# First image's input stage: other PSUM banks, other engines, other load order, z gates moved into the scan

### Which function is being tuned?

```python
# block 1, per image: B=4 images, L=1024 pixels, DI=192 channels, N=16 states, K=4 directions
xh, z = split(gn(x) @ in_proj_w.T)             # 384 -> 192 + 192
xc = silu(depthwise_conv3x3(xh) + conv_b)      # u, also in column order, and both reversed
xs = stack(xc, xc_by_columns, and both flipped)
dts, Bs, Cs = split(einsum(xs, x_proj_w))      # ranks 24, 16, 16
dts = softplus(dts @ dt_projs_w + dt_projs_b)
h = h * exp(dt * A) + dt * u * B_t             # scan over 1024 pixels, for 16 states
y = sum_n(h * C_t) + D * u                     # the four directions are summed
x = x + (layernorm(y) * g + b) * silu(z) @ out_proj_w.T
# block 2: attention over the 1024 pixels, 12 heads, with rotary and relative positions
```

### Which lines change?

For the first image alone (f == 0): the pad, conv, z and bc products get PSUM banks of their own; caps, u gates, u copies, the b rows, the first two bf16 splits, the delta steps and delta*u move to VectorE; each TensorE job waits for its own load; the group norm's tiles are released one at a time; z sigmoids, caps and gates stand among the items of the first scan, and so do the loads of the C rows into BCS and of the second image's x. For the second image, the group norm's jobs stand two items later.

```diff
-PE_FIRST = {..., ("stats",): 4, ("xh", 0): 12, ("xh", 1): 12.5, ("xh", 2): 13, ...
+PE_FIRST = {..., ("stats",): 6, ("xh", 0): 14, ("xh", 1): 14.5, ("xh", 2): 15, ...
-DVE_FIRST = {..., ("stats", 0): 0, ("stats", 1): 1, ("stats", 2): 2, ("moments",): 2.5, ("var",): 6}
+DVE_FIRST = {..., ("stats", 0): 2, ("stats", 1): 3, ("stats", 2): 4, ("moments",): 4.5, ("var",): 8}
-ACT_FIRST = {..., ("rstd",): 8.2, ("norm", 0): 9, ("norm", 1): 10, ("norm", 2): 11, ("xh",): 15.5,
+ACT_FIRST = {..., ("rstd",): 10.2, ("norm", 0): 11, ("norm", 1): 12, ("norm", 2): 13, ("xh",): 17.5,
+PE_BEGIN = ([("stats",)] + [("xh", k) for k in range(CT)] + [("pad", k) for k in range(CT)]
+            + [("conv", m, j) for m in range(2) for j in range(9)]
+            + [("dts", 0), ("z", 0, 0), ("z", 0, 1), ("z", 0, 2), ("dts", 1), ("dts", 2), ("dt",),
+               ("bc", 0), ("bc", 1), ("bc", 2), ("z", 1, 0), ("z", 1, 1), ("z", 1, 2)])
+DVE_BEGIN = [("stats", 0), ("stats", 1), ("stats", 2), ("moments",), ("var",), ("columns",), ("cap", 0), ("u", 0),
+             ("ucopy", 0), ("ucopy", 1), ("cap", 1), ("u", 1), ("ucopy", 2), ("ucopy", 3), ("brows",), ("bchi",),
+             ("delta", 0), ("split",), ("bcmid",), ("delta", 1), ("delta", 2), ("times_u",)]
+ACT_BEGIN = ([("rstd",), ("norm", 0), ("norm", 1), ("norm", 2), ("xh",), ("pad",), ("a_neg",), ("acc", 0),
+              ("sig", 0, 0), ("sig", 0, 1), ("sig", 0, 2), ("acc", 1), ("sig", 1, 0), ("sig", 1, 1), ("sig", 1, 2),
+              ("z", 0), ("dts",)] + [("soft", step) for step in range(SOFT_STEPS)] + [("z", 1), ("bclo",)])
+ACT_ZERO = {("sig", 3, 0): 1.5, ("sig", 2, 0): 2, ("sig", 3, 1): 11, ("sig", 3, 2): 11.5, ("sig", 2, 1): 12,
+            ("sig", 2, 2): 12.5}
+POOL_ZERO = {("cap", 3): 5, ("cap", 2): 6, ("gate", 1): 16, ("gate", 0): 17}
+SP_ZERO = {("bcs",): 3, ("next_x", 0): 3.1, ("next_x", 1): 3.2, ("next_x", 2): 3.3, ("z_store",): 24}
...
+        def job_place(f, what, part=0):
+            if f:
+                return JOB
+            return {"pad": banks(2), "conv": (banks(4), banks(6))[part], "z": (banks(4), banks(6))[part],
+                    "bc": banks(2)}[what]
...
# SyncE: order of the first loads
+            load_mats({"group_mean": KEPT["group_mean"]}, mean_loaded)
+            load_mats({"w_in": SCAN_MATS["w_in"]}, w_in_loaded)
             for name in COLS:
                 sp.dma_start(COL[name][:, :], cols[name]).then_inc(columns.sem, 16)
-            load_mats({"group_mean": KEPT["group_mean"]}, columns)
-            load_mats({"w_in": SCAN_MATS["w_in"]}, first_mats)
...
-            for job in in_order(SP_FRONT):
-                front(0, *job)
+            front(0, "b_store")
...
# TensorE
                 elif what == "xh":
-                    if k == 0:
-                        pe.wait_ge(xn_normed.sem, xn_normed.at(f + 1))
+                    if k == 0 and f == 0:
+                        pe.wait_ge(w_in_loaded.sem, w_in_loaded.at(1))
+                    pe.wait_ge(xn_normed.sem, xn_normed.at(CT * f + k + 1))
...
-                    if j == 0 and m == 0:
+                    if j == 0 and f == 0:
+                        ready = (xh_saved, xp_saved)[m]
+                        pe.wait_ge(ready.sem, ready.at(1))
+                        pe.wait_ge(taps_loaded.sem, taps_loaded.at(2))
...
+                    if k == 0 and f == 0:
+                        pe.wait_ge(acc_saved.sem, acc_saved.at(part + 1))
...
+                    if f == 0 and which == 0:
+                        ready = u_ready if k else u_gated
+                        pe.wait_ge(first_mats.sem, first_mats.at(len(SCAN_MATS) - 1))
+                        pe.wait_ge(ready.sem, ready.at(1))
+                    elif f == 0 and k == 0:
+                        pe.wait_ge(xp_saved.sem, xp_saved.at(1))
...
-            pe.wait_ge(columns.sem, columns.at(N_COLUMNS))
-            pe.wait_ge(first_mats.sem, first_mats.at(len(SCAN_MATS)))
-            for job in in_order(PE_FRONT):
-                front(0, *job)
-            dt_product(0, 0)
+            for job in PE_BEGIN:
...
# VectorE: begin() does cap, u, ucopy, brows, bchi, bcmid, delta and times_u of the first image, as
# ScalarE's and GpSimd's functions did
+            def begin(what, *args):
...
+                elif what == "u":
+                    m, = args
+                    dve.wait_ge(sig_ready.sem, sig_ready.at(m + 1))
+                    dst, src = ((U01[:, 0, :], ACC[:, 0, :]), (ACC[:, 1, 0:HALF], ACC[:, 1, 0:HALF]))[m]
+                    dve.tensor_tensor(dst, src, sig_home(m), ALU.mult).then_inc(u_gated.sem, 1)
...
-            for job in in_order(DVE_FRONT):
-                front(0, *job)
+            for job in DVE_BEGIN:
+                begin(*job)
...
# ScalarE
-                    last = normalise(0, XN, k)
-                    if k == CT - 1:
-                        last.then_inc(xn_normed.sem, 1)
+                    normalise(0, XN, k).then_inc(xn_normed.sem, 1)
...
                     if f:
                         act.wait_ge(b_stored.sem, b_stored.at(2 * f))
+                        act.wait_ge(z_gated.sem, z_gated.at(2 * f))
                     act.activation(XH, JOB, ACT.Copy).then_inc(xh_saved.sem, 1)
...
+                    for job in due(ACT_ZERO, i) if b == 0 else ():
+                        front(0, *job)
...
# GpSimd
-            for job in in_order(POOL_FRONT):
-                front(0, *job)
-            for step in range(3):
-                delta(0, step)
-            times_u(0)
+            front(0, "rest")
...
+                    for job in due(POOL_ZERO, i) if b == 0 else ():
+                        front(0, *job)
```

More of the change, by code:

```diff
@@ L50 @@
             ("bc", 2): 74.5}
-PE_FIRST = {**PE_FRONT, ("stats",): 4, ("xh", 0): 12, ("xh", 1): 12.5, ("xh", 2): 13, ("pad", 0): 21, ("pad", 1): 21.5,
+PE_FIRST = {**PE_FRONT, ("stats",): 6, ("xh", 0): 14, ("xh", 1): 14.5, ("xh", 2): 15, ("pad", 0): 21, ("pad", 1): 21.5,
             ("pad", 2): 22}
@@ L71 @@
              ("ucopy", 3): 51, ("dts",): 73, ("brows",): 77, ("bchi",): 77.5, ("bcmid",): 80.5, ("bclo",): 87}
-ACT_FIRST = {**ACT_FRONT, ("rstd",): 8.2, ("norm", 0): 9, ("norm", 1): 10, ("norm", 2): 11, ("xh",): 15.5, ("pad",): 25,
+ACT_FIRST = {**ACT_FRONT, ("rstd",): 10.2, ("norm", 0): 11, ("norm", 1): 12, ("norm", 2): 13, ("xh",): 17.5, ("pad",): 25,
              ("acc", 0): 33, ("acc", 1): 43, ("z", 1): 48, ("sig", 0, 0): 33.5, ("sig", 0, 1): 41, ("sig", 0, 2): 42,
@@ L392, in half, with by_column, grid @@
             return slice(h * HALF, (h + 1) * HALF)
-        N_COLUMNS = len(COLS) + 1
+        def by_column(ap):
+            return ap.rearrange("p (h w) -> p w h", w=IMG)
+        def grid(ap):
+            return ap.rearrange("p (w h) -> p w h", h=IMG)
+        N_COLUMNS = len(COLS)
         LATER = [name for name in KEPT if name not in ("group_mean", "last_taps")]
@@ L487, in _ @@
             sp.dma_start(SEL[:, :, :], sel_in).then_inc(consts.sem, 16)
-            for job in in_order(SP_FRONT):
-                front(0, *job)
+            front(0, "b_store")
             for b in range(B):
                 for i in range(ITEMS):
+                    for job in due(SP_ZERO, i) if b == 0 else ():
+                        front(0, *job)
                     for f, job in front_due(SP_FRONT, SP_FIRST, b, i):
@@ L616, in front @@
                         pe.wait_ge(dt_free.sem, dt_free.at(SEQ * (f - 1) + (2 if f == 1 else 1)))
+                    else:
+                        pe.wait_ge(mean_loaded.sem, mean_loaded.at(1))
                     pe.wait_ge(gn1_stats.sem, gn1_stats.at(f + 1))
@@ L627, in front @@
                     k, = args
-                    if k == 0:
+                    if k == 0 and f:
                         pe.wait_ge(xh_saved.sem, xh_saved.at(f + 1))
@@ L632, in front @@
                     for part, row, first_row, n_rows in ((0, 1, 0, 15), (1, 0, 15, 16), (0, 16, 15, 2), (1, 16, 31, 1)):
-                        last = pe.matmul(PADDED[XT * part:XT * part + XT, row * IMG:(row + n_rows) * IMG],
+                        last = pe.matmul(job_place(f, "pad")[XT * part:XT * part + XT, row * IMG:(row + n_rows) * IMG],
                                          W["w_in"][:, k, P:DI], XN[:, k, first_row * IMG:(first_row + n_rows) * IMG],
@@ L639, in front @@
                     m, j = args
-                    if j == 0 and m == 0:
+                    if j == 0 and f == 0:
+                        ready = (xh_saved, xp_saved)[m]
+                        pe.wait_ge(ready.sem, ready.at(1))
+                        pe.wait_ge(taps_loaded.sem, taps_loaded.at(2))
+                    elif j == 0 and m == 0:
                         pe.wait_ge(xp_saved.sem, xp_saved.at(f + 1))
-                        if f == 0:
-                            pe.wait_ge(taps_loaded.sem, taps_loaded.at(2))
-                        elif f >= 2:
+                        if f >= 2:
```

(118 more changed lines are left out.)

25 lines of the change are left out of this document (16 added, 9 removed).

### What did one profiled run look like?

The page is one execution under the profiler, slowest core; times in us unless marked ns, Lnnn a source line. Parts: engine busy times, 40 slices in busy tenths (PEclk is TensorE's granted clock), DMA queues, the critical chain, the costliest instruction groups (busy, mean ns, idle before and its releaser), DMA issues. The chain is left out here.

```text
span 3092.4 us, 40835 instructions
## 1 busy us (share of the span) xinstructions
PE 2684.6 (87%) x16088; PEld 1346.6 (44%) x16088; DVE 2242.5 (73%) x2157; ACT 1614.7 (52%) x1972; POOL 1351.2 (44%) x624
## 2 busy tenths in 40 slices
PE   5579788988889878687767999999999999999999
PEld 2134233333333333232322565555555565556555
DVE  0398988899888998899992566646665566646665
ACT  2464655555555556555541456625564356525564
POOL 1577887887778877788670200011000300011000
PEclk9799999999999999999996999999999999999999
DMA  2344544455444555445551210120120210120110
GB/s 78 108 142 129 163 150 144 150 140 168 165 145 148 142 170 167 154 160 140 197 172 36 76 36 18 39 75 1 36 56 14 63 36 22 35 76 1 35 36 22
DMA packets 93526, 297.03 MB, mean 96 GB/s; under 512 B 16172, under 2 KB 18872, under 8 KB 93208
## 3 DMA queue, kind: packets, MB, share of 16 engines
q1 hardware_dynamic: 93336, 294.43, 30.8%
HBM read 238.27 MB, written 23.07 MB: 85 GB/s over the span
## 5 line engine op out<-in xcount | busy, mean ns | idle before, releaser
L1599 POOL TENSOR_TENSOR arena<-arena 128x1024 f32<-128x1024 f32 x384 | 903.2, 2357 | 307.4 <-DVE arena L1081 297.7
L1081 DVE TENSOR_TENSOR_SCAN arena<-PS,arena 128x1024 f32<-128x1024 f32 x384 | 879.0, 2289 | 102.2 <-ACT PS L1442 70.9
L577 PE MATMUL PS<-arena,ident 128*128 128x512 f32 x1536 | 762.0, 620 | 15.0 <-ACT arena L1453 12.8
L1442 ACT ACTIVATE PS<-arena,a_inf,a_neg 128x1024 f32<-128x1024 f32 x384 | 463.8, 1208 | 586.3 <-DVE arena L1081 580.3
L1201 DVE CUSTOM_DVE_ANT_1 arena<-PS,arena 128x1024 f32<-128x1024 f32 x384 | 467.7, 1219 | 323.4 <-PE PS L880 321.8
L1526 ACT ACTIVATE arena<-arena,neg_max 128x1024 f32<-128x1024 f32 x384 | 441.0, 1148 | 494.8 <-DVE neg_max L1201 494.8
L1089 DVE TENSOR_TENSOR arena<-arena,PS 128x1024 f32<-128x1024 f32 x384 | 460.8, 1200 | 57.7 <-PE PS L568 56.4
L568 PE MATMUL PS<-arena,sel 96*128 96x512 bf16 x768 | 239.4, 394 | 295.5 <-DVE arena L1089 291.7
L1629 POOL TENSOR_TENSOR arena<-arena 128x512 f32<-128x512 f32 x48 | 68.4, 1425 | 955.2 <-ACT arena L1495 955.2
L880 PE MATMUL PS<-arena 64*128 64x512 f32 x1536 | 431.6, 640 | 19.3 <-DMA arena<-arena 12.8
L577 PEld LDWEIGHTS PS<-arena,ident 128*128 128x128 f32 x1536 | 302.5, 198 | 275.0 <-issue 221.4
(11 more groups left out here) (125 smaller groups left out, 2205.3 us busy)
## 6 DMA issues: line engine op xcount, KB each, us to landing
arena<-b_rows SPq DMA_DIRECT2D x256, 512.0 KB, 3.7
arena<-b_rows SPq DMA_DIRECT2D x256, 256.0 KB, 3.9
arena<-arena SPq DMA_DIRECT2D x192, 128.0 KB, 3.3
arena<-arena SPq DMA_DIRECT2D x120, 64.0 KB, 2.6
normed<-x_in SPq DMA_DIRECT2D x12, 512.0 KB, 5.4
residual<-x_in SPq DMA_DIRECT2D x12, 512.0 KB, 5.6
x<-residual SPq DMA_DIRECT2D x12, 512.0 KB, 5.3
xn<-residual SPq DMA_DIRECT2D x12, 512.0 KB, 4.7
```

Source lines behind the costliest of these rows:

```text
L577: last = pe.matmul(dst[:, half(h)], lhs, rhs[:, half(h)], start=start, stop=stop, skip_group_check=True)
L1081: dve.tensor_tensor_scan(HS[:, at % 2, ::step], DA[:, ::step], DBU[:, at % R3, ::step], 0.0, ALU.mult, ALU.add).then_inc(scan_done.sem, 1)
L1442: act.activation(DA, DELTA[:, tile % 2, :], ACT.Exp, bias=a_inf[:, col:col + 1], scale=a_neg[:, col:col + 1]).then_inc(da_ready.sem, 1)
L1599: pool.tensor_tensor(DBU[:, at % R3, :], DU[:, tile % 2, :], BSB[:, at % R3, :], ALU.mult).then_inc(dbu_ready.sem, 1)
```

### How fast was the old version?

| | before |
|---|---|
| time, median of 3 runs | 3094.7 us |
| the profiled execution's own time | 3094.16 us |
| its span in the trace | 3092.4 us |
| busy: TensorE / VectorE | 87% / 73% |
| busy: ScalarE / GpSimd | 52% / 44% |

### What was predicted before the run?

The prediction took the opening as one chain of short steps, where a removed wait is time removed: first scan 48 us earlier, minus 6 given back, 42 us off, giving 3053 us, range 3044 to 3063.

### Faster or slower?

Change in run time: -1.4%.

| | before | after |
|---|---|---|
| time, median | 3095.5 us (3093.9 to 3096.3, 4 runs) | 3054.1 us (3041.5 to 3055.8, 4 runs) |
| ratio after / before | | 0.9858, 95% interval 0.9831 to 0.9885 |
| the profiled execution's own time | 3094.16 us | 3041.46 us |
| its span in the trace | 3092.4 us | 3039.7 us |

The kernel is 41.4 us faster by the medians.

The account below looks back on a forecast made before the run.

Parts of the forecast that it names:

- one chain of single steps: Opening before the first scan: short steps on one pair of PSUM banks, so a wait removed there is time removed.
- First product at about 18 us: Opening: with x, group_mean and w_in loaded first and products started tile by tile, xh expected at about 18 us.
- second convolution saved at about 52: Opening: pad products need no save, convolutions run back to back; the save at 64.31 comes at about 52, 12 us earlier.
- From there to the softplus: Second convolution's save to softplus: u gates, VectorE copies, dts and one z product remain; about 14 us for 47, gain 33.
- From softplus to first scan: End of opening: VectorE halves GpSimd's 2.3 us steps but takes b rows and splits; about 17 us for 19.9, gain 3.
- Give-back of 4.7 us by the z gates: First scan's items 16 and 17: two gates of 2.3 us on GpSimd without a pause, charged in full at 4.7 us.
- Give-back of 1.5 us by ScalarE: First scan's items 11 and 12: z sigmoids meet the second image's norms on ScalarE, charged 1.5 us.
- Total give-back in the first image 6 us: First image's scan: gates' 4.7 us and ScalarE's 1.5 us, taken as 6 off the 48 us gained.
- 48 against 49.2: End of opening: the prediction had the first scan start 48 us earlier, at about 83 us.
- The way to slower: First image: GpSimd stays behind, all 96 items take 4.6 us, not 3.8; costs 74 us against 48, 3121 us; slower: 0.02.

### Why was the prediction right, and where it was not?

The prediction said 3053 us; 3054.1 us was measured, 41.4 us less than before. The main cause is that the opening, the first image's input stage, which nothing overlaps, became 49.2 us shorter: the first scan starts at 81.97 instead of 131.16 us, and 45.3 us of this are left when the first image's scan ends. Four parts of the change were tested one at a time:

- The loads by need and the norm tile by tile, put into the old kernel alone, brought the first scan forward by 11.2 us and the time down by 10.8 us.
- Caps, gates, copies, casts and delta steps back on ScalarE and GpSimd in the changed kernel made the first scan 15.7 us late.
- All products back in one pair of PSUM banks, with the order of jobs that this forces, made it 16.0 us late.
- The z sigmoids, caps and gates (the work on the second half of the input product) back in the opening, behind the splits, made it 10.4 us late.

These sum to 53 us against 49, so the parts overlap a little, and none is the cause by itself. The opening was one chain of single steps, as the prediction had it, and nearly all of what was taken off it, shortened or run beside another step arrived at the first scan. Not tested by themselves were the second image's group norm, two items later, and the loads among the items of the first scan.

Point by point:

- First product at about 18 us, second convolution saved at about 52, 12 us earlier: it was 16.47 and 49.77, 14.5 us earlier. The mechanism held, as loads by need alone brought the first product to 16.61 us; of the 2.2 us on top, 1.5 were there at the first product.
- From there to the softplus 14 us instead of 47, a gain of 33, by taking z sigmoids, caps, gates and ScalarE's copies out of the line: it was 13.4 us (49.77 to 63.16), a gain of 33.6.
- From softplus to first scan about 17 us, a gain of 3: it was 18.8, a gain of 1.1. 1.7 of the missing 1.8 us are one delta step on VectorE that took 2.95 us instead of 1.23 while GpSimd's split ran at the same time (see the last section).
- Give-back of 4.7 us by the z gates at items 16 and 17, "right where GpSimd runs without a pause and the scan already waits for it": this step failed. With and without the gates these items take the same time, 3.90 and 4.2 us. The prediction had read a wait of 23.8 us for GpSimd in the window from the first scan on as waits at these items; it was a single wait, the 23.79 us ahead of the very first scan, which the window caught by its edge; in the same window GpSimd stood idle for 15.2 us, waiting for the scan. That GpSimd had no pause at the gates was true, but it was ahead by up to its three buffers and used up only this lead.
- Give-back of 1.5 us by ScalarE at items 11 and 12, where z sigmoids meet the norms of the second image: it was 1.65 us, as each of the two items took 4.39 us, and 3.57 with this z work in the opening.
- Total give-back in the first image 6 us: it was 3.9 in the trace. Beside the 1.65, 0.5 came from the first nine items and 1.7 from items 39 and 40, where VectorE waits 1.1 and 1.0 us for TensorE in and right behind a stretch whose mean granted clock was 0.90, and the old kernel had 1.00 at the same items (and waits of 0 and 0.5 us).

Both errors of size go the same way, 1.2 us too little at the first scan (48 against 49.2) and 2.1 us too much given back, so that with the measured terms the forecast would have been 3049 us (3094.7, from which it started, minus 45.3). Two batches of the changed kernel had medians of 3054.1 and 3048.4 us, 41.4 and 44.7 us below the old kernel beside them. The runs differ by up to 14 us (3041.5 to 3055.8), and not where the change acts: two traces of it agree to 0.4 us until the end of the first image, and part in the later scans and behind them, where the slower one had 24 us more with TensorE at half its clock. That the median came within 1 us of the forecast is partly luck of this spread.

The way to slower (GpSimd behind for the whole image, 3121 us) did not come about. Over the whole first image no scan of the changed kernel waits for GpSimd, and an item takes 3.90 us in the mean, against 3.86 before. Slow items such as 29 to 31 take 5.4 to 5.8 us in both kernels, and VectorE waits there for TensorE's C product (1.8 to 2.2 us each).

### What carries over to other kernels?

An opening that nothing overlaps is a chain: work that can wait until the steady stage is worth nearly its full length when moved there (10.4 us out of the chain for 1.7 us in the scan, measured up to item 32), and products in different PSUM banks let TensorE run ahead of the copies (16.0 us at the first scan, with the order of jobs that one pair of banks forces). Before charging a wait to the items of a window, look for the single instruction that holds it, above all at the window's edge; and more work on an engine without a pause costs nothing while it still has finished buffers in hand. Where the runs of one kernel spread by 14 us, compare parts of a change by marks in the trace (the start of the first scan, of item 32, of item 96) that repeat to 0.4 us.

### What did the runs show of the hardware?

VectorE and GpSimd took turns where both worked from SBUF to SBUF. In the changed kernel, VectorE:

```profile
73.84 1.22 DVE L1110 TENSOR_TENSOR arena<-arena 128x1024 f32<-128x1024 f32 x1
75.17 2.95 DVE L1114 TENSOR_TENSOR arena<-arena 128x1024 f32<-128x1024 f32 x1
78.22 1.23 DVE L1118 TENSOR_TENSOR arena<-arena 128x1024 f32<-128x1024 f32 x1
```

and GpSimd's split beside it:

```profile
74.01 3.03 POOL L1677 TENSOR_TENSOR arena<-arena 128x1024 f32<-128x1024 f32 x1 [73.59 <-DVE arena L1101]
```

With everything in one pair of banks the same split ran alone, and the delta steps long behind it:

```profile
78.38 2.12 POOL L1676 TENSOR_TENSOR arena<-arena 128x1024 f32<-128x1024 f32 x1 [77.96 <-DVE arena L1100]
```

```profile
91.55 1.23 DVE L1109 TENSOR_TENSOR arena<-arena 128x1024 f32<-128x1024 f32 x1 [1.14 <-ACT arena L1549]
92.89 1.23 DVE L1113 TENSOR_TENSOR arena<-arena 128x1024 f32<-128x1024 f32 x1
```

Alone the split takes 2.12 us and the step 1.23 us. Side by side the split took 3.03 (it began 1.05 us before VectorE's first step ended) and the second step 2.95 (it began 1.87 us before the split ended): each took as much longer, to 0.2 us, as the other's instruction still ran when it began. The Trainium skill, "SBUF — State Buffer", section "SBUF: two separate sides", says that VectorE and GpSimd have one pair of ports in common, an exclusive lock held for the full instruction, taken by a VectorE operation with two SBUF inputs against a GpSimd operation that reads SBUF; the traces agree, to 0.2 us. The product by C, with one input in PSUM, took 1.18 to 1.22 us in all 384 items, and GpSimd was at work beside 380 of them.

A cap (tensor_scalar, one input, f32, 128x1024) took 0.69 us on VectorE and 2.76 on GpSimd; a gate (tensor_tensor, two inputs) 1.22 and 2.34. The Trainium skill, "VectorE: DVE Perf Modes", section "The perf-mode tier table", has tensor_scalar in f32 in SBUF at twice the rate of tensor_tensor. The traces agree: with half the columns the cap took 0.43 us and the gate 0.69, so 512 more columns cost 0.26 and 0.53 us, and what is left of each, about 0.17 us, is a fixed part.

TensorE's granted clock changes between its two levels, 1.2 and 2.4 GHz, in the midst of the scans, in different places from run to run of the same kernel: 65 and 82 us at the lower level between scan 96 and the last in two traces, with 1120.6 and 1124.3 us for that stretch. TensorE's busy share over a whole image does not tell the two traces apart: in the third image's scan it was busy 313 of 377 us at a mean of 0.98 and 319 of 381 us at 0.96. Over seven traces of six kernels the one with 65 us at the lower level and the two with 102 us differ by 8 us in that stretch; what sets off a lower stretch is not shown.
